# Self attention's value product with the values as the stationary operand, on four column quarters of TensorE

**Profiler page.** The page is one execution under the profiler, slowest core; times in us unless marked ns, Lnnn a source line. Parts: engine busy times, 40 slices in busy tenths (PEclk is TensorE's granted clock), DMA queues, the critical chain, the costliest instruction groups (busy, mean ns, idle before and its releaser), DMA issues. The chain is left out here.

```text
span 891.6 us, 15097 instructions
## 1 busy us (share of the span) xinstructions
PE 863.6 (97%) x5136; PEld 752.9 (84%) x5136; DVE 612.6 (69%) x1730; ACT 562.3 (63%) x1103; POOL 572.0 (64%) x516
## 2 busy tenths in 40 slices
PE   5989999999999999999999999999999999999997
PEld 4779888988898889888898889888988887878896
DVE  5577766767676767776776677766776676567655
ACT  3466674757576666656675667665757586665753
POOL 2666766874687477757675767577757664445654
PEclk9999999999999999999999999999999999999999
DMA  7141213131212121222222222221221130300000
GB/s 243 56 136 43 77 55 104 29 94 35 94 39 84 47 80 51 66 64 66 66 62 70 61 66 66 64 68 61 61 70 27 45 134 17 124 1 1 0 11 11
DMA packets 26694, 56.87 MB, mean 64 GB/s; under 512 B 3458, under 2 KB 20650, under 8 KB 26618
## 3 DMA queue, kind: packets, MB, share of 16 engines
q1 hardware_dynamic: 26618, 55.91, 19.9%
HBM read 55.44 MB, written 0.46 MB: 63 GB/s over the span
## 5 line engine op out<-in xcount | busy, mean ns | idle before, releaser
L1153 DVE TENSOR_TENSOR p_lo<-pT,p_hi 125x512 fp32r<-125x512 f32 (+1 forms) x384 | 238.3, 621 | 186.8 <-ACT p_hi L820 184.2
L820 ACT CAST p_hi<-pT 125x512 fp32r<-125x512 f32 (+1 forms) x384 | 203.4, 534 | 230.7 <-PE pT L445 229.8
L1573 POOL TENSOR_SCALAR p_rows<-p_rows,inv 128x1500 f32<-128x1500 f32 x112 | 171.5, 1531 | 176.1 <-DVE inv L1148 173.6
L1135 DVE CUSTOM_DVE_ANT_0 p_rows<-scores,bias_rows 128x500 f32<-128x500 f32 x336 | 224.8, 669 | 9.1 <-PE scores L434 9.0
L445 PEld LDWEIGHTS pT<-ident,p_rows 128*125 128x125 f32 x1344 | 193.9, 187 | 30.2 <-DVE p_lo L1153 12.7
L445 PE MATMUL pT<-ident,p_rows 128*125 128x128 f32 x1344 | 215.3, 276 | 4.2 <-DVE p_lo L1153 3.4
L811 ACT ACTIVATE p_rows<-p_rows,min_all 128x1500 f32<-128x1500 f32 x112 | 174.1, 1554 | 15.3 <-DVE min_all L1143 15.2
L1566 POOL TENSOR_SCALAR bias_rows<-raw_mask 128x1500 bf16<-128x1500 uint8 x112 | 161.4, 1441 | 21.4 <-DVE xn L1097 12.1
L432 PE MATMUL scores<-kT_hi,q_hi 128*128 128x500 f32 x336 | 159.0, 473 | 4.5 <-DVE min_part L1135 1.7
L460 PE MATMUL outT<-p_hi,v_hi 125*128 125x512 f32 (+1 forms) x384 | 147.2, 383 | 0.0
L462 PE MATMUL outT<-p_hi,v_lo 125*128 125x512 f32 (+1 forms) x384 | 140.5, 366 | 0.0
(11 more groups left out here) (216 smaller groups left out, 1183.0 us busy)
## 6 DMA issues: line engine op xcount, KB each, us to landing
raw_mask<-in_mask SPq DMA_DIRECT2D x112, 187.5 KB, 2.3
raw_kT<-in_ctxT SPq DMA_DIRECT2D x16, 750.0 KB, 4.2
raw_v<-in_ctx SPq DMA_DIRECT2D x16, 750.0 KB
up_raw<-in_w_up SPq DMA_DIRECT2D x4, 896.0 KB, 4.7
down_raw<-in_w_down SPq DMA_DIRECT2D x4, 448.0 KB, 5.7
w_q<-in_wqT SPq DMA_DIRECT2D x2, 256.0 KB, 4.5
w_k<-in_wkT SPq DMA_DIRECT2D x2, 256.0 KB, 5.4
w_vo<-in_wvT SPq DMA_DIRECT2D x1, 512.0 KB, 5.2
```

The source lines that it names most:

```text
L820: nc.scalar.copy(p_hi[n % NP][:, 0:cols], pT[n % 2][0:KT, 0:cols]).then_inc(s_p_hi, 1)
L1135: nc.vector.tensor_tensor_reduce(out=p_rows[n % SLOTS][:, c * CH:(c + 1) * CH], in0=scores[g % 2][0:TR, 0:CH], in1=bias_rows[n % MASKS][:, ...
L1153: nc.vector.tensor_tensor(p_lo[n % NP][:, 0:cols], pT[n % 2][0:KT, 0:cols], p_hi[n % NP][:, 0:cols], ALU.subtract).then_inc(s_p_lo, 1)
L1573: nc.gpsimd.tensor_scalar(p[:], p[:], inv[:, n:n + 1], 1.0, ALU.mult, ALU.mult).then_inc(s_p, 1)
```

**Timings so far.**

| what | value |
|---|---|
| time, median of 3 runs | 892.46 us (889.42 to 894.01) |
| the profiled execution: its time, its span | 893.58 us, 891.6 us |
| TensorE busy, matmul records | 863.6 us (97%), 5136 |
| VectorE, ScalarE, GpSimd busy | 612.6 (69%), 562.3 (63%), 572.0 us (64%) |
| L820, ScalarE's cast of a turned block: idle ahead of it for PE pT | 229.8 us in 384 |
| L567, the value product | 128 records, 14.2 us, mean 267 ns |
| L574, the turn of the output | 8 records, 2.1 us, mean 266 ns |
| L1342, the output scaled by the inverted sums | 16, 4.6 us, mean 286 ns |
| L1333, the reciprocals of the sums | 16, 4.0 us, mean 252 ns |
| L876, ScalarE's copy of the turned output | 8, 2.1 us, mean 268 ns |
| L1302, placing the values | 8, 3.4 us, mean 419 ns |

**Reference program.**

```python
scores = jnp.where(causal[None, None], scores, jnp.finfo(scores.dtype).min)
attn = jax.nn.softmax(scores, axis=-1)
ao = jnp.einsum('bhqk,bkhd->bqhd', attn, v).reshape(B, S, H * HD)
x = x + ao @ wo
```

**Change tried.** Before, the turned attention weights of two heads (112 keys of both, 120 queries) are the stationary operand, and the values with columns of ones move (36 columns), so queries are the rows of the result; the result is scaled on VectorE in two pieces, turned by TensorE and copied by ScalarE. After it, the values are the stationary operand: 32 columns for a group of four heads, of which two heads' columns are nonzero in each of two matmuls that are summed. Four groups go to four column quarters (partitions 32j to 32j+31 of the result), for each of the two batches of a pair, 64 and 56 columns moving: 16 matmuls. Eight more with 120 columns moving and a matrix of zeros and ones stationary make the softmax sums in the same places. The output comes out turned; VectorE inverts a 128 x 120 tile and multiplies a 128 x 120 tile into `aoT`. In the diff, "..." stands between its parts.

```diff
-        v_heads = kept("v_heads", [2 * SQ, 2, HH, 2 * DA + 2])
+        v_heads = kept("v_heads", [2 * SQ, 2, HH // 2, 2 * GROUP])
+        v_ones = kept("v_ones", [2 * SQ, 2 * GROUP])
         att = kept("att", [128, HA, SQ])
         attT = kept("attT", [2 * SQ, HH, ROWS])
-        att_max, att_inv = kept("att_max", [128, HA]), kept("att_inv", [128, HA])
-        ao, aoT = kept("ao", [128, D]), kept("aoT", [D, ROWS])
+        att_max = kept("att_max", [128, HA])
+        att_inv, aoT = kept("att_inv", [D, ROWS]), kept("aoT", [D, ROWS])
...
+        def own_columns(tile):
+            return tile.rearrange("p (x n) -> p x n", n=2 * DA)[:, 0:4:3, :]
...
-                    pe.wait_ge(s_aoT_sb, i)
+                    pe.wait_ge(s_attT_sb, 2 * i)
...
-                for hp in range(HH):
-                    mm = nc.tensor.matmul(misc[0][0:ROWS, AW * hp:AW * (hp + 1)], attT[:, hp, :], v_heads[:, :, hp, :],
-                                          start=True, stop=True)
-                mm.then_inc(s_ao, 1)
-            def turn_output(i):
-                pe.wait_ge(s_ao_sb, i + 1)
-                nc.tensor.transpose(misc[1][:, 0:ROWS], ao[0:ROWS, :], ident[0:ROWS, 0:ROWS]).then_inc(s_aoT, 1)
+                for two in range(2):
+                    cols = slice(ROW2 * two, (ROW2, ROWS)[two])
+                    for r in range(2):
+                        for j in range(HH // 2):
+                            nc.tensor.matmul(misc[0][GROUP * j:GROUP * (j + 1), cols],
+                                             v_heads[:, two, j, GROUP * r:GROUP * (r + 1)], attT[:, 2 * j + r, cols],
+                                             start=(r == 0), stop=(r == 1))
+                for r in range(2):
+                    for j in range(HH // 2):
+                        mm = nc.tensor.matmul(misc[0][GROUP * j:GROUP * (j + 1), 128:128 + ROWS],
+                                              v_ones[:, GROUP * r:GROUP * (r + 1)], attT[:, 2 * j + r, :],
+                                              start=(r == 0), stop=(r == 1))
+                        if r == 1:
+                            mm.then_inc(s_ao, 1)
...
-                if u == TURN_OUT_AT:
-                    turn_output(i)
...
-                nc.scalar.copy(v_heads[:, :, :, 2 * DA:],
-                               v_sel[:].rearrange("p (h two d) -> p h two d", two=2, d=DA)[:, :, :, 0]
-                               .unsqueeze(1).to_broadcast([2 * SQ, 2, HH, 2])).then_inc(s_v_ones, 1)
+                act.wait_ge(s_clear, 2)
+                nc.scalar.copy(own_columns(v_ones[:]), v_sel[:, 0:2 * 2 * DA].rearrange("p (r n) -> p r n", r=2)) \
+                    .then_inc(s_v_ones, 1)
...
-                    act.wait_ge(s_ao, i)
+                    act.wait_ge(s_ao, HH // 2 * i)
...
-            def take_aoT(i):
-                act.wait_ge(s_aoT, i + 1)
-                if i:
-                    act.wait_ge(s_wo, i)
-                nc.scalar.copy(aoT[:], misc[1][:, 0:ROWS]).then_inc(s_aoT_sb, 1)
...
-                    dve.wait_ge(s_ao, i)
-                nc.vector.tensor_tensor(
-                    v_heads[:, :, :, 0:2 * DA], misc[1][0:2 * SQ, 0:2 * D].rearrange("p (b h n) -> p b h n", b=2, n=2 * DA),
-                    v_sel[:].rearrange("p (h n) -> p h n", n=2 * DA).unsqueeze(1).to_broadcast([2 * SQ, 2, HH, 2 * DA]),
-                    ALU.mult).then_inc(s_v_sb, 1)
+                    dve.wait_ge(s_ao, HH // 2 * i)
+                else:
+                    dve.wait_ge(s_clear, 2)
+                for two in range(2):
+                    ins = nc.vector.tensor_tensor(
+                        v_heads[:, two, :, :].rearrange("p j (x n) -> p j x n", n=2 * DA)[:, :, 0:4:3, :],
+                        misc[1][0:2 * SQ, D * two:D * (two + 1)].rearrange("p (j r n) -> p j r n", r=2, n=2 * DA),
+                        v_sel[:].rearrange("p (j r n) -> p j r n", r=2, n=2 * DA), ALU.mult)
+                ins.then_inc(s_v_sb, 1)
...
-            def own_rows(h):
-                return misc[0][ROW2 * h:ROW2 * h + SQ, 0:AW * HH].rearrange("p (h b n) -> p h b n", b=2, n=2 * DA + 2)[:, :, h, :]
-            def own_inv(h):
-                return att_inv[ROW2 * h:ROW2 * h + SQ, :].rearrange("p (h two) -> p h two", two=2)
             def invert_sums(i):
-                dve.wait_ge(s_ao, i + 1)
-                then(*[nc.vector.reciprocal(own_inv(h), own_rows(h)[:, :, 2 * DA:]) for h in range(2)])
+                dve.wait_ge(s_ao, HH // 2 * (i + 1))
+                then(nc.vector.reciprocal(att_inv[:], misc[0][:, 128:128 + ROWS]))
             def take_ao(i):
                 if i:
-                    dve.wait_ge(s_aoT, i)
-                else:
-                    dve.wait_ge(s_clear, 1)
-                for h in range(2):
-                    ins = nc.vector.tensor_tensor(
-                        ao[ROW2 * h:ROW2 * h + SQ, :].rearrange("p (h two d) -> p h two d", two=2, d=DA),
-                        own_rows(h)[:, :, 0:2 * DA].rearrange("p h (two d) -> p h two d", d=DA),
-                        own_inv(h).unsqueeze(3).to_broadcast([SQ, HH, 2, DA]), ALU.mult)
-                ins.then_inc(s_ao_sb, 1)
+                    dve.wait_ge(s_wo, i)
+                nc.vector.tensor_tensor(aoT[:], misc[0][:, 0:ROWS], att_inv[:], ALU.mult).then_inc(s_aoT_sb, 1)
...
-            nc.gpsimd.memset(ao[:], 0.0).then_inc(s_clear, 1)
+            for tile in (v_heads, v_ones):
+                nc.gpsimd.memset(tile[:], 0.0).then_inc(s_clear, 1)
```

More of the change, by code:

```diff
@@ L36 @@
 NA, LAG_E = 5, 4
-AW = 2 * (2 * DA + 2)
 RMS_EPS = 1e-6
@@ L72 @@
 VALUES_AT, KEYS_AT, ATTEND_AT, TAKE_ATT_AT, TURN_ATT_AT, WEIGH_AT = 2, 3, (8, 9), (10, 12), (13, 15), 17
-TAKE_AO_AT, TURN_OUT_AT, OUT_AT = 18, 21, 23
+TAKE_AO_AT, OUT_AT = 18, 21
 SETUP_AT = 8
@@ L79 @@
 PROJECT_L, ROOTS_L, TURN_ROWS_L, QK_L, VALUES_L, ATTEND_L, TAKE_ATT_L, EXP_L, TURN_ATT_L = 0, (1, 2, 2, 3), 4, 5, 6, (8, 9), (9, 10), 11, (12, 13)
-WEIGH_L, TURN_OUT_L, OUT_L = 15, 17, 18
+WEIGH_L, OUT_L = 15, 17
 ROOTS_1, SCALE_1, TURN_1, LOGITS_1, EXP_1, RANK_1, PICK_1, TURN_GATES_1 = (19, 20, 21), 21, 23, 25, 26, (26, 27), 28, 30
@@ L264, in xattn_ffn_kernel @@
         s_att, s_att_sub, s_att_exp = sem("s_att"), sem("s_att_sub"), sem("s_att_exp")
-        s_attT, s_attT_sb, s_ao, s_ao_sb = sem("s_attT"), sem("s_attT_sb"), sem("s_ao"), sem("s_ao_sb")
-        s_aoT, s_aoT_sb, s_wo, s_z = sem("s_aoT"), sem("s_aoT_sb"), sem("s_wo"), sem("s_z")
+        s_attT, s_attT_sb, s_ao = sem("s_attT"), sem("s_attT_sb"), sem("s_ao")
+        s_aoT_sb, s_wo, s_z = sem("s_aoT_sb"), sem("s_wo"), sem("s_z")
         s_zn2, s_h2, s_h_hi, s_h_lo = sem("s_zn2"), sem("s_h2"), sem("s_h_hi"), sem("s_h_lo")
@@ L716, in last_pair @@
                     weigh_values(i)
-                if n == TURN_OUT_L:
-                    turn_output(i)
                 if n == OUT_L:
@@ L890, in self_attention @@
                         take_attT(i, c)
-                if u == TURN_OUT_AT + 1:
-                    take_aoT(i)
             def step(b):
```

**Forecast.** TensorE was taken to set the pace; per pair, 1.3 to 1.9 us added against 1.6 to 1.8 removed, with perhaps 0.1 saved elsewhere, gave -5 to +3 us, likeliest -0.5: 892.0 us, range 886.5 to 900.

**Outcome.** Run time stayed within half a per cent, down by 0.39%.

| | before | changed |
|---|---|---|
| time, median of 14 runs each | 890.56 us | 888.17 us |
| lowest and highest run | 888.96 to 896.87 | 887.03 to 892.66 |
| ratio to before, 95% interval | | 0.9961 (0.9944 to 0.9978) |
| the profiled execution: its time, its span | 893.58, 891.6 us | 887.06, 884.9 us |
| TensorE busy, matmul records | 863.6 us, 5136 | 854.5 us, 5384 |

A forecast was written before the change was run, and what follows sets the result against it.

The forecast's parts named there:

- TensorE sets the pace where the product stands: In one unit of every second batch TensorE is busy 97% of the span, so its time counts in full, eight times.
- The old product costs 1.61 us: On TensorE, the sixteen records of the old value product (L567) hold it 1.61 us a pair, which the change removes.
- the turn of the output about 0.17 us: On TensorE, removing this turn may bring nothing, as a 0.29 us wait for p_lo follows its 0.17 us.
- The new product costs 1.3 to 1.9 us a pair: On TensorE, 24 matmuls (48 records) on column quarters, with shape changes, add 1.3 to 1.9 us a pair.
- 0.8 us of streams on four quarters: On TensorE, four records run at once, so a quarter's eight 60-column and four 120-column records take 0.8 us.
- if records can't start closer than 0.03 us: On TensorE, a least spacing of 0.03 us between records would make the new product's records take 1.4 us.
- 0.5 us for the change of tile shape: On TensorE, idle time of 0.37 us ahead of such a block and 0.34 behind, 0.5 us of it not hidden.
- Two reciprocals of 0.25 us and two products become one each on VectorE: On VectorE, fewer instructions, with ScalarE's removed copy, save perhaps 0.1 us a pair where TensorE waits for p_lo.
- The strongest way to the slower side: On TensorE, column quarters don't overlap: 48 records stream 3.2 us in turn, about +1.9 us a pair, kernel 907 us.

**Why the prediction was right in its range and wrong in two of its steps.**

The kernel was predicted at 892.0 us, 886.5 to 900, with 0.6 on a change within 0.5%. It took 888.17 us, 0.4% faster (ratio 0.9961, 0.9944 to 0.9978). The likeliest change was put at -0.5 us; it is about -3.5, near the faster end of the -5 to +3 us that its terms were summed to. **The main cause is that the four column quarters of TensorE streamed at once: the value product costs 1.06 us a pair for 1.61. With all its matmuls sent to one quarter (their results overwriting one another) the same records cost 3.54 us and the kernel 910.04 us.** Of the 0.55 us a pair, 0.37 us go back to a reciprocal on VectorE.

- *TensorE sets the pace where the product stands, so its time there counts in full.* Right. The unit of the product (unit 17 of the 24 that make a batch) went from 3.14 to 2.60 us, by what the product became shorter, and the next three units kept their length to 0.02 us.
- *The old product costs 1.61 us, the turn of the output about 0.17 us that a wait for p_lo, VectorE's low part of a turned block, hides.* Right. With the turn and its copy taken out and the projection in the turn's place, that unit (unit 21) stayed as it was (1.43 us for 1.42), and 0.14 us were won at the batch's end, most likely through the 0.27 us copy that ScalarE no longer has ahead of an exponential; no run took the copy out by itself. That kernel took 889.81 us beside 890.68.
- *The new product costs 1.3 to 1.9 us a pair: 0.8 us of streams on four quarters, up to 1.4 us if records can't start closer than 0.03 us, and 0.5 us for the change of tile shape.* Mis-sized. The 0.2 us for 224 columns (0.89 ns a column; the prediction calls it about 2 cycles, and no trace shows how long a cycle is) and the four at once were right: on one quarter the 60-column records are 0.053 us apart (0.88 ns a column), on four 0.013 us. But 0.03 us was no floor, as these 0.013 us show. It was read from eight records whose spacing, by my estimate, their own 0.2 us streams set (four at once, then four more), so it bounds nothing. The shape's two changes cost an estimated 0.2 us, not 0.5: 1.06 less the 0.83 us that one quarter's records take at the spacings of the one-quarter run (8 x 0.053 + 4 x 0.102). The 0.5 us were taken from idle times of the weight loads, 0.37 and 0.34 us around a block of scores; TensorE itself started that block only about 0.1 us late: the last record ahead of it started at 198.69, those stood 0.24 us apart, and it started at 199.01. The new product looks the same in the changed kernel: 0.24 us idle ahead of its weight loads, but its first matmul only 0.10 us late (212.00 for 211.90).
- *Two reciprocals of 0.25 us and two products become one each on VectorE, a saving of perhaps 0.1 us a pair.* Wrong, and this is the step that failed in its sign: it cost 0.37 us a pair. The instruction count was halved but the free size went from 16 to 120 columns, and the reciprocal's time grew with its columns: 252 ns for 16, 902 ns for 120. The groups of the trace before had the price in two rows: 158 ns for 128x1 (L1148) and 252 ns for 56x16 (L1333), so 6.3 ns a column, and 158 + 119 x 6.3 = 0.91 us. The multiply of the same size costs 278 ns, so the two aren't alike.
- *Where the reciprocal hits.* It wasn't asked which instruction stands behind it in VectorE's list. It is the row minimum of the next scores. ScalarE's exponential (1.55 us) waits for that, its cast of a turned block waits behind the exponential, and TensorE waits for the cast's low part. So 0.36 us more reciprocal became 0.37 us more of TensorE's unit 21, in each of six batches (0.16 us in the seventh). With the reciprocal cut to 16 columns (252 ns, the output left unscaled) that unit fell from 1.79 to 1.14 us and the kernel took 883.36 us (ratio 0.9932, 0.9904 to 0.9960). With the whole reciprocal kept, but one unit later, behind the row minimum, and the projection back in unit 23, it fell to 1.07 us and the kernel took 883.84 us (ratio 0.9910, 0.9879 to 0.9940). What counts is the reciprocal's time ahead of the row minimum, not the sum of VectorE's work.
- *The strongest way to the slower side was quarters that don't overlap, +1.9 us a pair, 907 us.* This was sized right a pair: with one quarter the product's unit was 1.92 us longer than in the kernel before, and the kernel took 910.04 us beside 892.32.

That the sum came out inside its range is in part luck, because the two errors have opposite signs: the product was forecast 0.2 to 0.8 us too dear a pair, VectorE's part about 0.5 us too cheap. With the measured terms, -0.55 + 0.37 - 0.14 us for six pairs, about -0.5 us for the seventh and about -1.0 us for the last one among the experts (where no exponential hangs on the row minimum) give -3.4 us; the timelines have -3.6, the ratio -3.5.

**What to carry to other kernels.**

Price an instruction by its free size and its operation together: two rows of the same operation at different widths gave its price per column here (158 ns for 1 and 252 ns for 16 led to 0.91 us for 120, measured 902 ns), and one instruction took longer than the two it replaced (0.90 us for 0.54). For each instruction that grows, read what stands next in that engine's list and which engine waits for it; moving the grown one behind that neighbour won back here more than the whole growth (units 21 to 23 took 3.56 us for 4.07, the growth was 0.36 us), but only once its own reader was moved too. Small matmuls of which four at a time are independent can be worth moving to column quarters with few stationary columns (here 1.06 us for 1.61), and a spacing read from a handful of overlapping records is no floor (0.03 us read, 0.013 us measured).

**What the runs showed of the hardware.**

- Matmul records on fp32 operands with 120 stationary columns started 0.10 us apart in the kernel before, with 36 columns moving (the value product, (1.77 - 0.27) / 15) and with 8 (the router product, (0.91 - 0.24) / 7). With 32 stationary columns, all on one quarter, those with 60 moving columns started 0.053 us apart and those with 120 started 0.102 us apart, 0.88 and 0.85 ns a moving column. No run shows what sets the 0.10 us of the old form.
- On four column quarters the 32 records with 60 moving columns started 0.013 us apart, a quarter of the 0.053 us.
- Sorted quarter by quarter in the list, the product's unit was 0.07 us longer (2.67 us for 2.60). The 32 records then started within 0.45 us, where starts in the list's order at 0.053 us a record of one quarter would take an estimated 1.3 us.
- Behind a wait of 1.55 us for `k_heads` TensorE's granted clock fell to 0.50 of full speed in four of the eight profiles (its mean was 0.57 to 0.62 over four microseconds) and stayed at 1.00 in the other four. In the profile before, the steps of the experts shifted by about 1.5 us with it, more than four pairs gain by the change (4 x 0.33 us).
- VectorE's fp32 reciprocal took 157 ns for 1 column, 252 for 16 and 902 for 120, from PSUM in the last two cases, and 898 ns for 120 columns of `cos_t` from SBUF: about 6.3 ns a column, (902 - 157) / 119.
